# Layer 1's dense rows of a two-layer graph attention, one tile of 128 rows at a time

**Profiler page.** How to read it: one execution, slowest core, us unless ns; L and a number is a source line. 1 busy time by engine, 2 the same in 40 slices (tenths; PEclk the granted TensorE clock), 3 DMA queues, 4 the chain that set the end, 5 groups by cost and what they waited for, 6 DMA issues and landing times. The chain is left out here.

```text
span 1751.7 us, 37724 instructions
## 1 busy us (share of the span) xinstructions
PE 1612.5 (92%) x13955; PEld 1375.7 (79%) x13955; DVE 1208.7 (69%) x4595; ACT 974.4 (56%) x1367; POOL 646.9 (37%) x607
## 2 busy tenths in 40 slices
PE   6877999999999999999999994977799899998987
PEld 5646888888888888888888883755687788786876
DVE  6577898889888988877644444877555655655645
ACT  5988665666566656666666624765343344434432
POOL 0000000000000000000456654687777777777774
PEclk9998999999999999999999997988899999999999
DMA  9409988988898889888999934545344444444432
GB/s 313 173 27 370 371 307 315 359 321 309 310 356 326 311 307 359 326 327 326 360 387 387 364 98 128 127 136 160 107 132 113 112 136 124 113 134 116 131 110 87
DMA packets 142802, 410.60 MB, mean 234 GB/s; under 512 B 26194, under 2 KB 90067, under 8 KB 109907
## 3 DMA queue, kind: packets, MB, share of 16 engines
q1 hardware_dynamic: 108434, 329.85, 51.9%
q0 software_dynamic: 27904, 73.43, 14.9%
q10 hardware_dynamic: 6336, 5.77, 1.1%
HBM read 368.94 MB, written 40.03 MB: 233 GB/s over the span
## 5 line engine op out<-in xcount | busy, mean ns | idle before, releaser
L984 PE MATMUL banks<-HV,adjT 128*128 128x257 f16 x8192 | 939.0, 274 | 16.8 <-DVE adjT L658 8.9
L984 PEld LDWEIGHTS banks<-HV,adjT 128*128 128x128 fp8e4 x8192 | 792.9, 98 | 148.2 <-DVE HV L688 23.3
L1639 PE MATMUL banks<-Vp,adjp 128*128 128x257 f16 x2560 | 502.8, 278 | 82.0 <-DVE Vn L1438 40.7
L1264 POOL DMA_INDIRECT gat<-h_of_layer,rec x420 | 466.2, 1110 | 136.1 <-issue 124.2
L1639 PE MATMUL banks<-Vn,adjn 128*128 128x257 f16 x2560 | 501.8, 278 | 0.0
L444 ACT ACTIVATE adj_f<-adj_i 128x2048 fp8e4<-128x2048 int32 x256 | 480.1, 1898 | 6.2 <-DMA adj_i<-in_adj 6.1
L1639 PEld LDWEIGHTS banks<-Vp,adjp 128*128 128x128 fp8e4 x2560 | 250.8, 99 | 129.9 <-issue 46.0
L425 POOL DMA_DIRECT2D HV<-x_after_layer x44 | 26.8, 608 | 777.4 <-DVE rank L911 741.6
L1639 PEld LDWEIGHTS banks<-Vn,adjn 128*128 128x128 fp8e4 x2560 | 253.2, 99 | 41.4
L1300 ACT ACTIVATE adjn<-h1bc,nh 128x512 fp8e5<-128x512 f32 x320 | 208.4, 713 | 75.6 <-PE banks L1639 66.3
L1321 ACT ACTIVATE e<-gat,hb 128x5 f32<-128x5 f32 (+3 forms) x176 | 43.3, 293 | 262.0 <-DMA gat<-h_of_layer,rec 258.2
(11 more groups left out here) (158 smaller groups left out, 1419.1 us busy)
## 6 DMA issues: line engine op xcount, KB each, us to landing
adj_i<-in_adj SPq DMA_DIRECT2D x256, 1024.0 KB, 7.2
h_of_layer<-hh SPq DMA_DIRECT2D x64, 129.0 KB, 6.3
hs<-h_of_layer SPq DMA_DIRECT2D x64, 129.0 KB, 2.4
xt<-in_x SPq DMA_DIRECT2D x64, 128.0 KB, 6.7
packed_adj<-pk SPq DMA_DIRECT2D x64, 128.0 KB, 5.3
x_after_layer<-x SPq DMA_DIRECT2D x64, 128.0 KB, 6.5
HV<-in_x SPq DMA_DIRECT2D x14, 512.0 KB, 8.7
gat<-h_of_layer,rec POOLq DMA_INDIRECT x420
```

What stands on the lines that cost most here:

```text
L984: last = nc.tensor.matmul(acc[b][:, 0:DV], adjT_h[:, b, i, q, :, h], V0[:, jb, s, 0:DV], start=(jb == 0 and s == 0), stop=(jb == T - 1 and ...
L1264: pool.indirect_dma_start(gat[:, k % NBUF, s - s0, :], None, h_d, bass.IndirectOffsetOnAxis(ap=rec[:, m, s:s + 1], axis=0))\
L1639: mm = nc.tensor.matmul(bank[2 * i + part][:, 0:DV], m[:, i * P:(i + 1) * P], V[:, j, s, 0:DV], start=(j == 0 and s == 0), stop=(j == T - ...
```

**Timings so far.**

- time, median of 3 runs: 1753.35 us (1751.04 to 1754.64)
- the profiled execution's own time: 1753.64 us
- its span in the profile: 1751.7 us
- granted TensorE clock, mean: 0.971
- TensorE matmul busy: 1612.5 us (92%)
- VectorE / ScalarE / GpSimd busy: 1208.7 / 974.4 / 646.9 us

**Task.**

```python
h = jnp.maximum(_layernorm(x, axis=-1), 0.0)
h1 = h @ a[:d]
h2 = h @ a[d:]
e = jax.nn.leaky_relu(h1 + h2.T, negative_slope=0.01)
attention = jnp.where(adj > 0, e, NEG_BIG)
attention = jax.nn.softmax(attention, axis=1)
x = x + attention @ h
```

**Modification.** The dense tiles go one at a time: a loop body of 256 matmuls instead of 1024. The sums of a tile use four banks: two for columns 0 to 31 (in tiles of 128 nodes), two for columns 32 to 63. ScalarE copies the first half's sums out while the second half runs, and VectorE adds the second half's. A unit is still 64 matmuls, now 16 column tiles for one row tile instead of 4 column tiles for four, so a row tile has four units. Each sign mask is 128 wide instead of 512, and there are 1280 of them instead of 320. All 64 tiles of `Vp` and `Vn` are built within the first tile's four units. In ScalarE's program the sign masks of the next unit now stand ahead of the weights of the gathered rows, and the weights are asked for one unit sooner. The schedule's `FIRST`, the length of a unit of the first group in units, goes from 1.35 to 2.2.

```diff
-        G = 4
-        NG = T // G
-        NGD = SP0 // G
-        GC = G * P
-        CB = 4
+        ND1 = SP0
+        CB = 16
         NC = T // CB
-        C = NGD * NC
+        C = ND1 * NC
...
-        FIRST = 1.35
+        FIRST = 2.2
         HEAD = 3.0
...
-            h1bc = sb("h1bc", [P, 2, GC], f32)
+            h1bc = sb("h1bc", [P, 2, P], f32)
+            sums = sb("sums", [P, 2, DV], f32)
...
# ScalarE
-                def scale_sums(g, first):
-                    act.wait_ge(fac_ready, g * 2 + 2)
-                    if not first:
-                        act.wait_ge(o_ready, g * G)
-                    for i in range(G):
-                        nc.scalar.activation(evn[:, i, :], bank[2 * i + 1][:, 0:D], ACT.Copy,
-                                             scale=fac[:, 1, i:i + 1]).then_inc(evn_ready, 1)
+                def copy_half(t):
+                    act.wait_ge(unit_used, (t * NC + NC // 2) * 2)
+                    if t is not 0:
+                        act.wait_ge(o_ready, t * 2)
+                    for s in range(2):
+                        nc.scalar.activation(sums[:, s, :], bank[s][:, 0:DV], ACT.Copy).then_inc(half_ready, 1)
...
-                    g, c = n // NC, n % NC
-                    if g == 0:
+                    t, c = n // NC, n % NC
+                    if t == 0:
                         for j in range(CB):
                             high_halves(c * CB + j, j % HS, (c * CB + j) // HS * 16 + 16)
+                    if c == NC // 2:
+                        copy_half(t)
+                    if n + 1 < C:
+                        t1, c1 = (n + 1) // NC, (n + 1) % NC
+                        if c1 == 0:
+                            act.wait_ge(h1bc_in[t1 % 2], 16 * (t1 // 2 + 1))
+                        for h in range(2):
+                            signs(2 * n + 2 + h, n + 1, t1 % 2, c1, h, 2 * n + 2 + h >= RB)
...
-                    for k in range(weighed, lead_of(rows_by[n + 1])):
+                    soon = rows_by[min(n + 2, C)]
+                    for k in range(weighed, lead_of(soon)):
                         weights(k)
                         weighed = k + 1
...
# VectorE
+                def add_half(t):
+                    dve.wait_ge(unit_used, (t * NC + NC) * 2)
+                    dve.wait_ge(half_ready, t * 2 + 2)
                     for s in range(2):
+                        nc.vector.tensor_tensor(sums[:, s, :], sums[:, s, :], bank[2 + s][:, 0:DV], ALU.add)\
+                            .then_inc(sums_ready, 1)
...
-                    if g > 0 and c == 0:
-                        take_sums(g - 1)
-                    if g > 0 and c == 1:
-                        add_negatives(g - 1)
+                    if t > 0 and c == 0:
+                        add_half(t - 1)
+                    if t > 0 and c == 1:
+                        add_sums(t - 1)
...
# TensorE
+                                if j % (T // 2) == 0:
+                                    if not first:
+                                        pe.wait_ge(sums_ready if j else half_ready, t * 2 - 1 + part)
                                 for s in range(2):
                                     mm = nc.tensor.matmul(
+                                        bank[j // (T // 2) * 2 + part][:, 0:DV],
+                                        m[:, at, k, :, jb % 2], V[:, j, s, 0:DV],
...
-                group(0, True)
-                with pe.Fori(1, NGD) as g:
-                    group(g, False)
+                tile(0, True)
+                with pe.Fori(1, ND1) as t:
+                    tile(t, False)
```

More of the change, by code:

```diff
@@ L1018, in _ @@
                 aggregate(T - 1, 1, turn_at=None)
-        G = 4
-        NG = T // G
-        NGD = SP0 // G
-        GC = G * P
-        CB = 4
+        ND1 = SP0
+        CB = 16
         NC = T // CB
-        C = NGD * NC
+        C = ND1 * NC
+        assert T % 2 == 0 and ND1 % 2 == 0 and NC == 4
         HS = 4
@@ L1080, in two_layer_graph_attention @@
             Vn = sb("Vn", [P, T, 2, ROW], f16)
-            adjp = sb("adjp", [P, 2, UB * CB // 2, GC], u16)
+            adjp = sb("adjp", [P, 2, UB * CB // 2, P], u16)
             adjp_h = adjp[:, :, :, :].bitcast(f8).rearrange("p b i (r h) -> p b i r h", h=2)
-            adjn = sb("adjn", [P, 2, CB // 2, GC], u16)
+            adjn = sb("adjn", [P, 2, CB // 2, P], u16)
             adjn_h = adjn[:, :, :, :].bitcast(f8).rearrange("p b i (r h) -> p b i r h", h=2)
             adjn_b = adjn[:, :, :, :].bitcast(f8e5).rearrange("p b i (r h) -> p b i r h", h=2)
-            pkg = sb("pkg", [P, 2, G, T // 2 * WPB], u16)
-            tiles = sorted(range(T), key=place)
-            h1bc = sb("h1bc", [P, 2, GC], f32)
+            pkg = sb("pkg", [P, 2, T * WPB], u16)
+            tiles = sorted(range(T), key=lambda t: (place(t)[1], place(t)[0], place(t)[2]))
+            h1bc = sb("h1bc", [P, 2, P], f32)
             hs = sb("hs", [P, HS, ROW], f32)
-            x1g = sb("x1g", [P, G, D], f32)
-            evn = hs[:, :, 0:D]
-            early = x1g[:, :, :].rearrange("p g n -> p (g n)")
+            sums = sb("sums", [P, 2, DV], f32)
+            early = sb("early", [P, 4 * D], f32)
+            x1g = early[:, 0:D]
             E, sM, dM = [early[:, i * 2 * T:(i + 1) * 2 * T].rearrange("p (s t) -> p s t", s=2)
@@ L1114, in two_layer_graph_attention @@
             ab = idf[:, :].rearrange("p (s t) -> p s t", s=2)
[L1115 to L1118, removed]
+            den2 = cnt[:, 0:2]
+            den = cnt[:, 2:3]
+            rd = cnt[:, 3:4]
+            fac = cnt[:, 4:6]
             h_in = [sem(f"h_in{i}") for i in range(HS)]
@@ L1151, in two_layer_graph_attention @@
             masks_seen = sem("masks_seen")
-            pos_taken = sem("pos_taken")
-            evn_ready = sem("evn_ready")
+            sums_ready = sem("sums_ready")
+            half_ready = sem("half_ready")
             den2_ready = sem("den2_ready")
@@ L1174, in _, with load_words, load_h1 @@
             def _(sp):
[L1175 to L1184, removed]
+                def load_words(t, b):
+                    sp.dma_start(pkg[:, b, :], pk_d[bass.ds(t, 1), :, :].rearrange("o p n -> p (o n)"))\
+                        .then_inc(pkg_in[b], 16)
+                def load_h1(t, b):
+                    sp.dma_start(h1bc[:, b, :], h1_d[bass.ds(t, 1), :].partition_broadcast(P)
+                                 .rearrange("p o n -> p (o n)")).then_inc(h1bc_in[b], 16)
                 for b in range(HS):
@@ L1188, in _ @@
                 load_words(0, 0)
-                load_words(0, 1)
+                load_words(1, 1)
                 sp.wait_ge(h1T_sb, 1)
@@ L1197, in _, with store_out, tile @@
                     sp.dma_start(hs[:, t % HS, :], h_rows(tiles[t])).then_inc(h_in[t % HS], 16)
[L1199 to L1208, removed]
+                def store_out(t, m, h):
+                    sp.wait_ge(o_ready, t * 2 + 2)
+                    sp.dma_start(out_v[:, bass.ds(m, 1), h, :].rearrange("p o d -> p (o d)"), x1g)\
+                        .then_inc(o_out, 16)
+                def tile(t, m, b, more, first):
                     if not first:
-                        store_out(g - 1)
-                        sp.wait_ge(o_out, g * 16)
+                        store_out(t - 1, m - 1 + b, 1 - b)
+                        sp.wait_ge(o_out, t * 16)
                     else:
@@ L1215, in group @@
                         sp.wait_ge(ab_ready, 1)
[L1216 to L1228, removed]
+                    sp.dma_start(x1g, x1_d[bass.ds(t, 1), :, :].rearrange("o p n -> p (o n)")).then_inc(x1g_in, 16)
+                    if more:
+                        sp.wait_ge(bits_ready, t * NU + NU)
+                        load_words(t + 2, b)
+                        sp.wait_ge(sign_ready, (t * NC + NC) * 2)
+                        load_h1(t + 2, b)
+                for t in range(ND1):
+                    tile(t, t // 2, t % 2, t < ND1 - 2, t == 0)
+                store_out(ND1 - 1, ND1 // 2 - 1, 1)
+                sp.wait_ge(o_out, ND1 * 16)
                 for b in range(NOUT):
@@ L1231, in _, with general @@
                 with sp.If(sp.value_load(redi[0:1, 0:1]) > 0):
[L1233 to L1240, removed]
-                        for b in range(2):
[L1242 to L1246, removed]
+                    for b in range(2):
+                        load_words(ND1 + b, b)
+                        load_h1(ND1 + b, b)
+                    def general(m, b, more, first):
+                        t = m * 2 + b
+                        if not first:
+                            store_out(t - 1, m - 1 + b, 1 - b)
+                            sp.wait_ge(o_out, t * 16)
+                        sp.dma_start(x1g, x1_d[bass.ds(t, 1), :, :].rearrange("o p n -> p (o n)"))\
+                            .then_inc(x1g_in, 16)
+                        if more:
+                            sp.wait_ge(bits_ready, t * NU + NU)
```

(179 more changed lines are left out.)

**Outcome.** New time over old: 1.0182, so slower.

The changed kernel takes 1785.3 us (median of 8 runs, 1779.12 to 1789.52) against 1753.03 us for the kernel before on the same chips (8 runs). The ratio is 1.0182, 95% interval 1.0164 to 1.02: slower by 32 us. The profiled execution took 1781.02 us, its span is 1778.9 us, 27.2 us more than before.

What follows compares the result with a forecast made beforehand. TensorE and GpSimd were taken to bound the stage side by side, with GpSimd setting the end: free from about 1160 us, 586 us of instructions to near 1746, then some 14 us of tail, giving 1760 us, range 1738 to 1780.

Steps and rivals of the forecast that it cites:

- GpSimd is as tight as TensorE, and the change makes it start late: Whole stage: TensorE 96.32 us busy; GpSimd 77.55 in 100, the rest issue time; late first row delays the gathers.
- GpSimd stands still for 30 us or more and runs freely from about 1160 us: First tile: GpSimd fills four buffers, about 24 gathers, then waits until VectorE adds the first row in the third unit.
- a unit of the first tile, put at 20 us: First tile: one unit holds 16 tiles of `V`, some 20 us: 13 high halves, 4.5 masks, waits for loads.
- 434 instructions of GpSimd at 1.35 us, 586 us: From about 1160 us: GpSimd's remaining gathers and scatters, some 434 at 1.35 us, take 586 us, ending near 1746 us.
- The last unit of matmuls and the sums behind it add some 14 us, less than before: End of the stage, after GpSimd's last instruction: some 14 us more, less than when sums of four tiles were taken.
- TensorE gains, and its gain becomes waiting for masks: Matmul loop: 22.8 us between groups and part of the `Vn` wait go, becoming waits for masks behind gathered rows.
- The 22.8 us of waits between groups: TensorE in the kernel before: its waits between groups, 22.8 us, which the change was to take away.
- ScalarE's short masks fit: ScalarE's 1280 short masks: estimated 0.28 us each, 18 us in a tile of 28.6 us, so they fit.

**Why the prediction had the direction and missed the size.**

The forecast was 1760 us, in a range of 1738 to 1780, with slower as the likeliest outcome; 1785.3 us were measured. The main cause is GpSimd standing still in the first tile. The change puts all 64 tiles of `V` into four units of 64 matmuls, and VectorE adds gathered rows by units, so GpSimd filled its four buffers and then waited 68.8 us for VectorE (11.9 us before). From 1300 to 1700 us it was busy without a gap in both kernels (294 instructions in 400 us), so the 20 instructions that it was behind by 1300 us stayed lost: 27.2 us at 1.36 us each, and the profiled spans differ by 27.2 us. A schedule that adds the first gathered row later in the old kernel made GpSimd wait 45.2 us at one stretch there (47.2 us in the changed kernel), and that kernel took 1785.3 us, as slow as the changed one; two more gather buffers in the changed kernel gave 17.6 us back; 64 gathers left out took it to 1758.0 us.

Point by point:

- *GpSimd is as tight as TensorE, and the change makes it start late:* right, and it carried the forecast of a slowdown. With the 64 gathers left out the old kernel fell by 34 us, so GpSimd had set its end as well.
- *GpSimd stands still for 30 us or more and runs freely from about 1160 us:* too short by 9 us. It waited 47 and 16 us, and ran freely from 1168.7 us. The term that was too small is a unit of the first tile, put at 20 us: ScalarE's masks for the first three units began at 1077.1, 1103.0 and 1124.2 us, 26 and 21 us apart.
- *434 instructions of GpSimd at 1.35 us, 586 us:* right. The 391 gathers and 38 scatters from there to the end of the last gather (1753.1 us) took 584.4 us.
- *The last unit of matmuls and the sums behind it add some 14 us, less than before:* this is the step that failed most. From the end of the last gather to the end of the span it was 25.8 us, and 26.6 us in the kernel before, whose trace could have told it. The end hangs on masks two units ahead of it (14.4 us of matmuls): in the changed kernel they waited for a gathered row started 33.2 us before the end, in the kernel before for a scatter started 32.7 us before it, and the landing, the weights, the masks and the sums are on top of the matmuls. The tail is 12 of the 25 us missed. The late start is 9; 4 are that the profiled execution took less than the median of its kernel (1781.0 against 1785.3), 2 that the time is longer than the span, and the instructions gave 2 back.
- *TensorE gains, and its gain becomes waiting for masks:* wrong. TensorE had no gain to lose. It waits longer for `Vn` than before (49.7 against 40.7 us); the likely reason is that the 256 matmuls of the first tile cover less of the building of `V` than the 1024 of a group did. With 64 gathers left out of both kernels the tile loop took 1758.0 us and the loop of groups 1719.3: of the 35.5 us between their profiled spans, some 22 us lie ahead of 1300 us and 14 us behind. The 22.8 us of waits between groups were given back and more was paid. This loss did not add to that of GpSimd; it lay in its shadow, about 5 us above the time of the kernel before. That the wrong step cost the forecast nothing is luck: where a schedule with earlier rows made `V` ready 25.9 us later still, TensorE set the end, at 1791.8 us.
- *ScalarE's short masks fit:* nearly. One costs 0.30 us of ScalarE (383.8 us for 1280), near the estimate of 0.28, and with half of them left out from the second tile on the kernel gained 6.5 us of the 32. The Trainium skill's page "ScalarE: Activation LUTs", section "What ACT_TABLE_LOAD costs", gives about 280 ns and 0.833 ns an element for an activation whose bias is a column of one value a partition, as the masks have it, with some 93 ns of overlap back to back; from these figures I estimate 387 ns for one 128 wide and 294 ns from one to the next. The trace agrees: 393 ns, and 300 ns from one to the next. With the 64 gathers left out TensorE still waited 23.5 us for masks after 1190 us in the tile loop; how much of that is the masks' own length was not tried.

**What to carry to other kernels.**

When two engines are full side by side, ask of a change what each of them does in the stretch that it reshapes, the start above all; work lost there by an engine that never idles again is missing at the end, here 20 instructions or 27.2 us, whatever the loop behind it gains. A schedule counted in units of one engine's work changes its meaning when the work in a unit changes: here four units took the place of sixteen, and the buffers that had carried GpSimd over three short units had to carry it over two long ones. And read the tail from the trace of before, back along the chain of waits from the end, rather than adding it up from the steps that one can think of.

**What the runs showed that was not expected.**

GpSimd's idle time grew by 54.2 us in the changed kernel and its last gather came only 28.0 us later, because the gathers got shorter, 440.5 us of busy time in place of 466.2. Nearly all of that lies ahead of 1300 us; from 1300 to 1700 us a gather takes 1.05 us in the kernel before and 1.06 in the changed one, and the shortest take 0.94. The gathers of the kernel before from 1100 to 1170 us, and those of the changed one from 1070 to 1100 us:

```profile
L1264 POOL DMA_INDIRECT gat<-h_of_layer,rec x35 | 50.5, 1443 | 18.9 <-issue 10.1 <-DVE sacc L1534 8.8
```

```profile
L1266 POOL DMA_INDIRECT gat<-h_of_layer,rec x23 | 22.9, 996 | 7.0 <-issue 7.0
```

In the kernel before single ones took over 3 us there. It looks as if the gathers ran longer beside the building of `V`, but that alone is not it: in the changed kernel VectorE builds `V` from 1083 us on, and the 12 gathers from 1083.8 us until GpSimd stands still took 0.94 to 1.23 us. Where the wait was put into the old kernel the gathers stayed long (465.5 us), and 35 us of added waiting moved the last gather by 37. What lengthens them stays open.
